# Score rows through DMA transposes, GELU as one function, dense modulation products, weighting over four key tiles

**Trace summary.** One profiled execution on the slowest core, in us unless ns is written; L12 is line 12 of the kernel. 1 busy time (PEld: TensorE's weight loads), 2 busy tenths in 40 slices (PEclk: granted clock), 3 DMA queues, 4 the chain that ended last, 5 costly groups with the idle time before them and its releaser, 6 DMA issues.

```text
span 514.4 us, 12244 instructions; the slowest of 8 cores (509.6 to 514.4 us)
## 1 busy us (share of the span) xinstructions
PE 442.9 (86%) x4698; PEld 313.1 (61%) x4698; DVE 355.2 (69%) x934; ACT 301.6 (59%) x641; POOL 99.2 (19%) x106
## 2 busy tenths in 40 slices
PE   2668899999997789999987779989999997869844
PEld 2345566777776456666766646567686785754424
DVE  5478768668654886678876588886868767685621
ACT  1446657676654476567766468665765775525611
POOL 2554000005355250000032220000000513102000
PEclk9888979999877998799999799999999999998956
DMA  8001900000000400000000000000000000000000
GB/s 198 30 1 34 294 3 3 2 2 2 3 1 1 121 2 1 1 2 3 2 1 2 1 1 2 3 1 3 2 1 2 1 1 2 2 0 1 3 0 6
DMA packets 2639, 9.48 MB, mean 18 GB/s; under 512 B 652, under 2 KB 1292, under 8 KB 2435
## 3 DMA queue, kind: packets, MB, share of 16 engines
q1 hardware_dynamic: 2584, 8.71, 6.1%
HBM read 8.64 MB, written 0.07 MB: 17 GB/s over the span
## 4 chain that ended last, share of the span: by engine, by line
PE 71%; DVE 15%; ACT 6%; issue 4%; DMA 1%; SPq 1%; POOL 1%; ACTq 0%; DVEq 0%; POOLq 0%
PE ps L703 11%; PE ps L628 10%; PE ps L689 10%; PE ps L669 8%; PE ps L629 8%; PE ps L758 7%; PE ps L783 4%; PE ps L676 3%; DVE mx L976 3%; PE ps L768 3%; PE ps L770 3%; PE ps L712 2%; PE ps L624 1%; DVE k_rows L1143 1%; DVE k_parts L1137 1%
## 5 line engine op out<-in xcount | busy, mean ns | idle before, releaser
L976 DVE TENSOR_REDUCE mx<-ps 128x1 f32<-128x512 f32 (+1 forms) x208 | 129.1, 643 | 35.0 <-PE ps L669 33.8
L812 ACT ACTIVATE probs<-ps 128x512 f32<-128x512 f32 x208 | 116.4, 593 | 31.0 <-PE ps L689 28.4
L669 PE MATMUL ps<-k_rows,q_rows 96*128 96x512 bf16 (+1 forms) x208 | 75.5, 385 | 13.1 <-DVE k_rows L1143 7.8
L703 PE MATMUL ps<-probs,v_unit 128*32 128x128 f32 x1664 | 80.3, 285 | 3.0 <-ACT probs L812 1.6
L689 PE MATMUL ps<-q_rows,k_rows 98*128 98x128 bf16 x832 | 77.6, 225 | 4.0 <-ACT q_rows L804 1.7
L689 PEld LDWEIGHTS ps<-q_rows,k_rows 98*128 98x128 bf16 x832 | 56.0, 100 | 28.5 <-issue 7.7
L1184 POOL TENSOR_TENSOR rstd<-var,half 128x1 f32<-128x1 f32 x29 | 16.2, 559 | 295.0 <-DVE var L1037 225.5
L1089 DVE SCALAR_TENSOR_TENSOR hid<-hid,hid_x 128x640 f32<-128x640 f32 x50 | 41.2, 826 | 28.8 <-ACT hid L852 22.1
L628 PE MATMUL ps<-hT,main 128*128 128x128 f32 (+1 forms) x250 | 56.0, 308 | 4.7 <-ACT hT_tail L832 4.3
L1143 DVE TENSOR_SCALAR k_rows<-ps 96x512 bf16<-96x512 f32 x64 | 43.4, 682 | 19.8 <-PE ps L783 19.2
L804 ACT ACTIVATE q_rows<-ps 2x512 bf16<-2x512 f32 x68 | 40.1, 589 | 28.2 <-PE ps L676 27.3
(11 more groups left out here) (167 smaller groups left out, 624.8 us busy)
## 6 DMA issues: line engine op xcount, KB each, us to landing
main<-in_main SPq DMA_DIRECT2D x1, 2666.0 KB, 16.9
main<-in_main SPq DMA_DIRECT2D x3, 720.0 KB, 8.3
ada<-in_ada SPq DMA_DIRECT2D x4, 432.0 KB
main<-in_main SPq DMA_DIRECT2D x4, 216.0 KB
X<-in_x SPq DMA_DIRECT2D x1, 288.0 KB, 4.8
ada_tail<-in_ada_tail SPq DMA_DIRECT2D x4, 54.0 KB
tail<-in_tail SPq DMA_DIRECT2D x3, 72.0 KB
tail<-in_tail SPq DMA_DIRECT2D x1, 180.2 KB
```

Of the source, the lines that this page charges most:

```text
L669: pe.matmul(bank[:, 0:width], q_rows[0:MROW, h, tile_cols(t)], keys[0:MROW, h, 0:width], start=True, stop=True).then_inc(max_psum, 1)
L703: last = pe.matmul(ps[OC * i:OC * (i + 1), OUTB, g * P:(g + 1) * P], v_unit[l % 2][:, kt, g * G + i, :], probs[:, n % RING, i, :], start=( ...
L812: act.activation(flat(probs[:, n % RING]), ps[:, KEYB + bank % 2], ACT.Exp).then_inc(key_read, 1)
L976: dve.tensor_reduce(mx[:, t, part, step[3]:step[3] + 1], scores[:, 0:width], AX.X, ALU.max).then_inc(max_read, 1)
```

**Old kernel.**

- time, median of 3 runs: 521.07 us (520.14 to 523.0)
- span of the profiled execution, slowest core: 514.4 us (cores from 509.6 to 514.4)
- granted TensorE clock, mean of the core: 0.921
- TensorE (PE) busy: 442.9 us, 86%
- VectorE (DVE) busy: 355.2 us, 69%
- ScalarE (ACT) busy: 301.6 us, 59%
- GpSimd (POOL) busy: 99.2 us, 19%
- DMA queues, share of 16 engines: 6.8%

**Reference program.**

```python
ada = jax.nn.silu(c) @ W_ada + b_ada
shift_msa, scale_msa, gate_msa, shift_mlp, scale_mlp, gate_mlp = jnp.split(ada, 6, axis=-1)
h = _modulate(_layernorm(x), shift_msa, scale_msa)
# _attention
qkv = (h @ W_qkv + b_qkv).reshape(b, l, 3, H, D)
q, k, v = (qkv[:, :, 0], qkv[:, :, 1], qkv[:, :, 2])
scores = jnp.einsum('blhd,bmhd->bhlm', q * D ** (-0.5), k)
attn = jax.nn.softmax(scores, axis=-1)
o = jnp.einsum('bhlm,bmhd->blhd', attn, v).reshape(b, l, c)
x = x + gate_msa * (o @ W_proj + b_proj)
h = _modulate(_layernorm(x), shift_mlp, scale_mlp)
x = x + gate_mlp * (jax.nn.gelu(h @ W_fc1 + b_fc1, approximate=True) @ W_fc2 + b_fc2)
```

**Patch.**

- The rows of queries and keys are turned by DMA transposes that the SP queue issues from SBUF to SBUF, half of the heads of a tile at a time; the maxima are written into the untransposed query rows, and four heads of these are transposed again for `max_rows`. TensorE's turning products and the ScalarE and VectorE copies out of PSUM go. There are eight semaphores for the landings. The rows are padded to 128.
- The GELU is one ScalarE function straight from PSUM, `Gelu_apprx_tanh`; the planner counts a table load of 1.3 us when it follows an exponential or the reverse.
- The modulation products (`mods`) are of 432 columns on a broadcast conditioning vector; the gates come out of the same products, shift and scale are picked from the diagonal by VectorE. They are no longer held back behind the first rows.
- The weighting products of up to four key tiles are issued together, `RING` grows from 6 to 8, and `v_unit` has 10 columns a head instead of 32.
- The loads of the later layers move from the SP queue to GpSimd's.
- The planner gets new durations, priorities, hops and the SP queue. A function that plans products whose result nobody reads is added, but its table is empty (`unread = {}`), so none is issued.

```diff
+MAXC = slice(MROW, KROWS)
+SPANS = 2
+SPAN = H // SPANS
+LANDS = 8
 OC = 32
-RING = 6
+RING = 8
...
+TOGETHER = 4
+WEIGHTINGS = ("pv", "pv_three", "pv_two", "pv_one")
...
+def weighted(l, t, g, kt):
+
+    kts = key_tiles(l, t, LATE if kt >= EARLY or t >= PARTED[l] else SOON)
+    return [k for k in kts if (k - kts[0]) // TOGETHER == (kt - kts[0]) // TOGETHER]
+
+
+def weighting(l, t, g, kt):
+
+    kts = weighted(l, t, g, kt)
+    return WEIGHTINGS[-len(kts)], l, t, g, kts[0]
...
-    "rows_q": (("PE", 0.25), ("ACT", 0.55)), "rows_k": (("PE", 0.29), ("DVE", 0.65)),
...
+    "rows_q": (("SP", 1.3),), "rows_k": (("SP", 1.3),),
...
+LANDING = {"rows_q": 2.1, "rows_k": 2.1, "max_rows": 1.4}
+TABLE_LOAD = 1.3
+TABLES = {"exp": "exp", "share": "exp", "logits": "exp", "fc1_last": "gelu", "fc1_b": "gelu"}
...
+    unread = {}
...
+        q_early = sb("q_early", [P, max(PARTED), H, P], BF16)
...
+        q_parts4 = [sb(f"q_parts{n}", [P, H, P], BF16) for n in range(NT)]
...
+        def queries_with_max(l, t, h):
+
+            return q_early[:, t, h] if t < PARTED[l] else q_rows[:, h, tile_cols(t)]
...
+            for n, step in enumerate(order["SP"]):
+                kind, l, t = step[0:3]
+                _, q_parts, k_parts, _ = projected(l, t)
+                if n >= LANDS:
+                    sp.wait_ge(rows_landed[n % LANDS], 16 * (n // LANDS))
+                if kind == "rows_k":
+                    heads = slice(step[3] * SPAN, (step[3] + 1) * SPAN)
+                    sp.wait_ge(k_split, no("split_k", l, t) + 1)
+                    parts, rows = k_parts[:, heads], k_rows[l % 2][:, heads, tile_cols(t)]
+                if kind == "rows_q":
+                    heads = slice(step[3] * SPAN, (step[3] + 1) * SPAN)
+                    sp.wait_ge(q_split, no("split_q", l, t) + 1)
+                    parts, rows = q_parts[:, heads], q_rows[:, heads, tile_cols(t)]
+                if kind == "max_rows":
+                    part, g = step[3:]
+                    heads = slice(g * G, (g + 1) * G)
+                    sp.wait_ge(max_split, no("max_split", *step[1:]) + 1)
+                    if part == LATE and t < PARTED[l]:
+                        sp.wait_ge(key_psum, use(KEY_BANKS, "exp", l, t, g, EARLY - 1) + 1)
+                    parts, rows = q_parts[:, heads], queries_with_max(l, t, heads)
+                sp.dma_start_transpose(rows, parts.rearrange("p h c -> p (h c)")).then_inc(rows_landed[n % LANDS], 16)
             sp.wait_ge(x_stored, no("add", LAST, 0) + 1)
             sp.dma_start(out, X[:, 0]).then_inc(out_stored, 16)
...
-                    take(DVE_BANK, dve_read, *step)
-                    for i in range(2 * step[2], 2 * step[2] + 2):
-                        c0 = ADA[i] * C
-                        two(ps[:, DVEB, i:i + 1], ada[l][:, c0:c0 + P], ada_tail[l][:, c0:c0 + P],
-                            sT[:, 0:1], sT[0:ONE + 1, 1:2])
-                        last = two(ps[0:TAIL, DVEB, P + i:P + i + 1], ada[l][:, c0 + P:c0 + C],
-                                   ada_tail[l][:, c0 + P:c0 + C], sT[:, 0:1], sT[0:ONE + 1, 1:2])
-                    last.then_inc(mods_psum, 1)
-                if kind == "gate":
-                    pe.wait_ge(silu_ready, 2)
-                    pe.wait_ge(ada_in[l], 48)
-                    cols = slice(GATES[step[2]] * C, (GATES[step[2]] + 1) * C)
-                    take(ACT_BANK, act_read, *step)
-                    two(ps[:, ACTB, 0:C], sB[:, 0], sB[0:ONE + 1, 1], ada[l][:, cols],
-                        ada_tail[l][:, cols]).then_inc(gates_psum, 1)
+                    if half:
+                        pe.wait_ge(ada_rest_in[l], 16)
+                    cols = slice(half * 3 * C, (half + 1) * 3 * C)
+                    two(ps[:, ACTB, 0:3 * C], sB[:, 0], sB[0:ONE + 1, 1], ada[l][:, cols],
+                        ada_tail[l][:, cols]).then_inc(mods_psum, 1)
                 if kind in ("max", "max_early", "max_late"):
                     t, h = step[2], step[3]
                     keys = k_rows[l % 2]
                     bank = turned_bank(MAX_BANKS, MAXB, max_read, *step)
+                    warm(bank, step)
                     if kind == "max_late":
                         first_head = h * LATE_HEADS
...
-                if kind == "max_rows":
-                    t, part, g = step[2:]
-                    pe.wait_ge(max_split, no("max_split", *step[1:]) + 1)
-                    take(ACT_BANK, act_read, *step)
-                    for i in range(G):
-                        last = pe.matmul(ps[MROW:KROWS, ACTB, i * P:(i + 1) * P], mx_parts[:, t, part, g * G + i, :], identb[:],
-                                         start=True, stop=True)
-                    last.then_inc(max_rows, 1)
...
                         last = pe.matmul(bank[:, i * P:(i + 1) * P],
-                                         k_rows[l % 2][0:KROWS, g * G + i, tile_cols(kt)],
-                                         q_rows[0:KROWS, g * G + i, tile_cols(t)], start=True, stop=True)
+                                         k_rows[l % 2][:, g * G + i, tile_cols(kt)],
+                                         queries_with_max(l, t, g * G + i), start=True, stop=True)
                     last.then_inc(key_psum, 1)
-                if kind == "pv":
+                if kind in WEIGHTINGS:
                     t, g, kt = step[2:]
-                    n = no(*step)
-                    pe.wait_ge(key_read, use(KEY_BANKS, "exp", *step[1:]) + 1)
                     part = SOON if kt < EARLY and t < PARTED[l] else LATE
                     kts = key_tiles(l, t, part)
                     before = no("out_copy", l, t, part)
                     if before and g == 0 and kt == kts[0]:
                         pe.wait_ge(out_copied, before)
-                    for i in range(G):
-                        last = pe.matmul(ps[OC * i:OC * (i + 1), OUTB, g * P:(g + 1) * P],
-                                         v_unit[l % 2][:, kt, g * G + i, :], probs[:, n % RING, i, :],
-                                         start=(kt == kts[0]), stop=(kt == kts[-1]))
+                    together = weighted(*step[1:])
+                    pe.wait_ge(key_read, use(KEY_BANKS, "exp", l, t, g, together[-1]) + 1)
+                    for kt in together:
+                        n = no("exp", l, t, g, kt)
+                        for i in range(G):
+                            last = pe.matmul(ps[OC * i:OC * i + HD + 1, OUTB, g * P:(g + 1) * P],
+                                             v_unit[l % 2][:, kt, g * G + i, :], probs[:, n % RING, i, :],
...
-                if kind in ("rows_q", "rows_k"):
-                    t, g = step[2:]
-                    _, q_parts, k_parts, _ = projected(l, t)
-                    queries = kind == "rows_q"
-                    if queries:
-                        pe.wait_ge(q_split, no("split_q", l, t) + 1)
-                        bank = turned_bank(KEY_BANKS, KEYB, key_read, *step)
-                    else:
-                        pe.wait_ge(k_split, no("split_k", l, t) + 1)
-                        bank = turned_bank(MAX_BANKS, MAXB, max_read, *step)
-                    parts = q_parts if queries else k_parts
-                    for i in range(G):
-                        last = pe.matmul(bank[0:MROW, i * P:(i + 1) * P], parts[:, g * G + i], identb[:],
-                                         start=True, stop=True)
-                    last.then_inc(key_psum if queries else max_psum, 1)
...
-                    part = ps[0:FR, ACTB, 0:P]
-                    act.activation(hid_x[0:FR, b, FC - 1], part, ACT.Copy, scale=0.5)
-                    act.activation(hid[0:FR, b, FC - 1], part, ACT.Square, scale=GELU_CUBE ** 0.5).then_inc(act_read, 1)
+                    act.activation(hid[0:FR, b, FC - 1], ps[0:FR, ACTB, 0:P], ACT.Gelu_apprx_tanh).then_inc(act_read, 1)
                 if kind == "fc1_b":
                     act.wait_ge(hid_psum, no(*step) + 1)
                     b = hidden_buffer(*step[1:])
-                    act.activation(flat(hid_x[:, b, 0:FC - 1]), ps[:, WIDE], ACT.Copy, scale=0.5)
-                    act.activation(flat(hid[:, b, 0:FC - 1]), ps[:, WIDE], ACT.Square,
-                                   scale=GELU_CUBE ** 0.5).then_inc(wide_read, 1)
-                if kind == "inner":
-                    act.wait_ge(hid_inner, no(*step) + 1)
-                    m = flat(hid[:, hidden_buffer(*step[1:])])
-                    act.activation(m, m, ACT.Tanh, scale=2 * GELU_SCALE).then_inc(hid_tanh, 1)
+                    act.activation(flat(hid[:, b, 0:FC - 1]), ps[:, WIDE], ACT.Gelu_apprx_tanh).then_inc(wide_read, 1)
                 if kind == "qkv_tail":
                     t = step[2]
                     qk, q_parts, k_parts, _ = projected(l, t)
...
+                    for i in range(2):
+                        dve.tensor_tensor_reduce(squares[:, 0:P], ps[:, ACTB, i * C:i * C + P], ident[:], 1.0, 0.0,
```

(109 more changed lines are left out.)

340 lines of the change are left out of this document (171 added, 169 removed).

**Forecast.** TensorE was taken as the bound, at 71% of the chain of waits. From 521 us, 87 for TensorE and 10 for VectorE and ScalarE came off and 27 came back: 451, predicted as 450 us, 424 to 486 for 8 times in 10.

**After the run.** Change in run time: -2.9%.

The changed kernel took 506.38 us (median of 4 runs, 501.1 to 507.95) against 520.61 us (519.72 to 523.0): a ratio of 0.971, with a 95% interval of 0.965 to 0.977. It is faster by 14 us, where 70 were forecast. (The kernel before has one run more here than in the table ahead.) One execution of the kernel with two loads moved (500.56 us) and three of the four with filled pauses are slow runs, in which one die lags at a lower clock, so that the latter kernel gets no ratio. The profiled execution spans 504.7 us on its slowest core; the others lie between 491.1 and 499.5.

What follows compares the result with a forecast made beforehand.

Steps and rivals of the forecast that it cites:

- Faster: Whole kernel: chance 0.92 that the changed kernel is faster, against 0.01 for within 0.5% and 0.07 for slower.
- 76.5 us of turning products and 10 us of modulation come off TensorE, and so off the end.: TensorE: removed key, query and maxima turning products plus denser modulation products save 87 us, mostly off the kernel's end.
- The DMA hops cost some 10 us.: Rows passing a DMA: hidden by other tiles mid-kernel, but adding some 10 us at start, between layers and in last layer.
- The forecast's rival: SP queue: 126 transposes run serially at 4 us, need 504 us, kernel near 560 us; no own chance, slower got 0.07.
- The clock costs 12 us.: TensorE: with less work it pauses more, so a lower granted clock adds 12 us; thin stretches already had 0.86 to 0.88.
- GELU and the copies bring 10 us, the table loads take 5.: VectorE and ScalarE: dropped row copies and GELU work save perhaps 10 us; table loads on the chain add some 5 us.
- the grouping: Weighting products on TensorE: as many and as wide as before, so issuing them together only removes small gaps.

**Why the prediction was wrong.**

Direction: right. Faster was given 0.92, and the kernel is faster, 506.4 against 520.6 us. The size was not: 450 us was forecast, with a range from 424 to 486.

**"76.5 us of turning products and 10 us of modulation come off TensorE, and so off the end."** This step failed by more than half. In the chain of waits of the kernel before, the turning lines (L783 and L676) held only 4.0% and 3.5% of the span, 39 us:

```profile
by line: PE ps L703 10.8%; PE ps L628 10.0%; PE ps L689 9.5%; PE ps L669 8.5%; PE ps L629 8.3%; PE ps L758 6.7%; issue 4.5%; PE ps L783 4.0%; PE ps L676 3.5%; DVE mx L976 2.9%; PE ps L768 2.8%; PE ps L770 2.5%; PE ps L712 1.7%; PE ps L624 1
```

I counted busy time where I had to count the chain. Even as busy time 76.5 us was too much: neighbouring products overlap these, and all other TensorE products cover 401.6 of the 442.9 us by themselves, so that 41 us were the turning products' own. TensorE's busy time fell by 55 us, where 87 were forecast. The modulation was near the forecast by luck: sixteen products were priced at 0.67 us, and 32 run at 0.79 us, 22.4 us together, but the gate products that go with them had taken another 8.8 us, so that 29.6 us became 22.4. With the loads out of their way, the transposes came to 495.5 - 475.4 = about 20 us of gain over turning on TensorE (two kernels whose orders differ, so a rough number).

**"The DMA hops cost some 10 us."** This is the step that failed most, and the main cause of the outcome. DMA and its queue took 17% of the chain, 86 us of 504.7. A large part was collisions. The weight loads of layers 1 to 3 go out at 54 to 63 and at 198 us (47 to 51 and 171 us before the change), and now the rows pass through DMA transposes there. With loads in flight one transpose of the maxima landed after 32.8 us instead of 2.5, and one of the keys after 13.2 instead of 3.3. All the engines stood behind the first: TensorE made 299 products from 60 to 115 us where the kernel before made 660. With layer 2's load in slices and later, the kernel took 494.6 us; with layer 3's as well 488.5; with layer 1's and the rest of layer 2's as well 475.4, at an unchanged order of all other work. So the collisions cost at least 31 us. I had given the loads in flight no price; their landing times stood in the profile before, 16.9 us for the largest. The forecast's rival, that all 126 transposes run one behind another at 4 us, did not come about: they overlap, with some transpose in flight for 304 us of the 504.7, though their landings add up to 484 us.

The rest of the gap is also DMA. With those loads moved, DMA and its queue are still 15% of the chain, 71 us of 474.2, where 10 were booked. How much of that an order made for it could hide was not settled; a run in which TensorE turned the maxima again took 537.6 us, because its planned order got worse.

**"The clock costs 12 us."** The granted clock fell further than thought, from about 0.925 to 0.86. But that followed from the waits. When TensorE's pauses were filled with products that nobody reads, the clock went up to between 0.906 and 0.957 and the kernel took 501.1 to 507.4 us, within the spread of the changed kernel; cores with an equally late transpose ended 6 us earlier at most. From 60 to 115 us the clock was 0.69 with the stall and 0.97 without it.

**"GELU and the copies bring 10 us, the table loads take 5."** Mis-sized. The change without its transposes, with GELU as one function, the dense modulation products and the joint weighting, took 495.5 us: 25 us less than the kernel before. The table loads were 34, 44 us of ScalarE's time, and with them the GELU is no lighter on ScalarE than before (63.9 us against 61.3); that ScalarE was busy 59 us less comes from the copies of the rows. VectorE lost 41.2 us by the GELU. Of the grouping I had said that it only removes small gaps; without the transposes the weighting products, as many and as wide as before, took 62.6 us instead of 80.3, and their share of the chain fell from 10.8% of 514.4 us to 8.8% of 493.8, some 12 us. How the 25 us divide among the three parts was not measured.

Put together: the three other parts -25 us, the transposes with the loads moved away about -20, the collisions +31, in sum -14. For the transposes alone the forecast had -76.5 + 10 = -66 us, and -20 + 31 = +11 were measured; that the other parts brought more than forecast hides some of it. Whoever sees only the -14 would take the transposes for a small gain; as changed, they are a net loss of 11 us against turning on TensorE (506.4 against 495.5), and with the loads moved out of their way a gain of 20.

The Trainium skill bears on this in two places. "DMA: Bandwidth & Descriptors", section "Rules for kernel authors", says that spreading DMAs over the queues of SP, ScalarE and GpSimd brings no bandwidth, as they all run on the same 16 engines and interleave. The trace agrees: the loads on GpSimd's queue held up the transposes on SP's. The same table says, among its rules on ordering: "A transpose next to ordinary DMAs needs nothing". In time, such neighbours went with a landing of 32.8 us here, where the median is 2.5. "VectorE: DVE Perf Modes", section "The three transpose paths", has 390 ns on TensorE and 1309 ns by DMA for a 128x128 bf16 block. The trace agrees in direction: eight blocks of key rows landed in 3.3 us by DMA, and before the change took about 2 x (28.0 / 64 + 0.682) = 2.2 us on TensorE with VectorE's copy, an estimate from the busy time of those groups.

**What to carry to other kernels.**

Price a work item by its share of the chain of waits, not by its busy time: 76.5 us of products were 39 us of the chain. Once a DMA is part of the compute path, any other DMA can be a rival of it: list what is in flight at the moment of each short one, and try issuing bulk loads, in slices, where nothing short is awaited. When a bundle of changes brings little, run it without its boldest part; here the change without its transposes, 11 us faster than the whole, showed that a gain was being given back.

**What the runs showed of the hardware that was not expected.**

- While the first transpose was late, the DMA engines were full at first and then only in part. On the slowest core of the changed kernel, in windows of its trace (busy us and instructions of PE, its weight loads, DVE, ACT and POOL, granted clock, DMA share, GB/s):

```profile
78.00:86.00 8.00, 0.00 (x0) 0.00 (x0) 0.00 (x0) 0.00 (x0) 0.00 (x0) 0.50 0.41 168
86.00:94.00 8.00, 0.00 (x0) 0.00 (x0) 0.00 (x0) 0.00 (x0) 0.00 (x0) 0.50 0.13 57
```

No compute engine worked for 16 us. The DMA shares of 0.41 and 0.13 say too little: this view books a packet's whole time in the window in which it starts. By the time that the packets of the same trace spent in flight, the 16 engines were at their full share until 78 us, then at 0.93, 0.67, 0.38 and 0.30 in four stretches of 4 us. Four packets of the weights, 21 KB each, had started by 77.6 us and ended at 92.7 us, 2 us before the transpose landed at 94.9. So it was late first beside full engines and then, it seems, behind a few that were not done; the trace doesn't tell the engines apart, and that last part stays a guess.

- The issue of a transpose on SP's queue took 1.17 us at the least, and up to 5.2 us in the changed kernel; with all three loads moved, the maxima's took 1.99 us at most. So where landings were late, issues took longer too.
- With its pauses filled by products that nobody reads, TensorE's clock rose by 0.05 to 0.09, and the time of the slowest core hardly moved.
- The same 2,666 KB load on the same queue took from 11.7 to 45.9 us on the eight cores of one execution of that kernel, and where it was short the transposes beside it were too: on the core with 11.7 us the latest took 13.0 us, on that with 45.9 us it took 46.4.
